# Counting outgoing edges on TensorE: the one-hots stored as [pair of columns, value, two], compared with numbers written twice

**Profiler page.** One profiled execution on the slowest core, in us unless ns is written; L12 is line 12 of the kernel. 1 busy time (PEld: TensorE's weight loads), 2 busy tenths in 40 slices (PEclk: granted clock), 3 DMA queues, 4 the chain that ended last, 5 costly groups with the idle time before them and its releaser, 6 DMA issues. The chain is left out here.

```text
span 5696.9 us, 103950 instructions
## 1 busy us (share of the span) xinstructions
PE 4532.4 (80%) x22391; PEld 3568.8 (63%) x22391; DVE 3783.9 (66%) x11700; ACT 1946.3 (34%) x6091; POOL 3599.6 (63%) x3930
## 2 busy tenths in 40 slices
PE   4577877786599996777777776676666799999998
PEld 3455555565399995555555554454333688888887
DVE  7846666667712126655555556666776799999997
ACT  1052222222022222422222252221000777777774
POOL 0147777776166661477777747777776377777771
PEclk9998899988799998999889988888777899999998
DMA  6045555554299996455555536666554388888884
GB/s 184 24 114 147 149 150 150 150 153 114 70 341 340 337 337 165 117 147 150 150 152 151 153 109 197 202 201 195 161 161 153 110 260 259 259 260 260 259 259 99
DMA packets 688908, 1046.77 MB, mean 184 GB/s; under 512 B 210427, under 2 KB 532825, under 8 KB 687664
## 3 DMA queue, kind: packets, MB, share of 16 engines
q0 software_dynamic: 174048, 461.21, 29.6%
q1 hardware_dynamic: 270449, 411.16, 22.7%
q10 hardware_dynamic: 243904, 168.82, 9.6%
HBM read 809.10 MB, written 237.32 MB: 184 GB/s over the span
## 5 line engine op out<-in xcount | busy, mean ns | idle before, releaser
L847 POOL DMA_INDIRECT agg_msg<-table,src_c x2346 | 2224.7, 948 | 714.3 <-issue 692.7
L955 PE MATMUL bank<-agg_msg,agg_hot 128*125 x4992 | 1667.0, 447 | 728.6 <-SPq L1050 529.7
L955 PEld LDWEIGHTS bank<-agg_msg,agg_hot 128*125 128x125 f32 x4992 | 1003.4, 216 | 1296.3 <-issue 1138.2
L873 DVE TENSOR_TENSOR acc<-acc,bank 125x256 f32 x2496 | 1048.6, 420 | 738.6 <-PE bank L955 713.5
L1932 POOL DMA_INDIRECT tp_src<-table,tp_idx x832 | 805.9, 969 | 299.2 <-issue 250.3
L1946 ACT ACTIVATE tp_hots<-tp_hot,tp_weight 128x125 f32<-128x125 f32 x2496 | 813.8, 390 | 276.7 <-PE bank L1963 235.4
L855 DVE TENSOR_SCALAR agg_hot<-iota_i,dst_p 128x126 f32<-128x126 f32 x2496 | 775.3, 312 | 52.9 <-PEq L1110 29.2
L1963 PEld LDWEIGHTS bank<-tp_msg,tp_hots 128*125 128x125 f32 x4992 | 679.8, 189 | 47.6
L1963 PE MATMUL bank<-tp_msg,tp_hots 128*125 128x128 f32 x4992 | 684.6, 274 | 0.0
L1997 DVE TENSOR_TENSOR acc<-acc,bank 125x512 f32 x832 | 612.7, 736 | 2.6 <-issue 1.3
L983 ACT ACTIVATE agg_made<-bank,agg_made 128x128 f32<-128x128 f32 x786 | 289.0, 368 | 858.9 <-PE bank L935 812.8
(11 more groups left out here) (365 smaller groups left out, 5624.2 us busy)
## 6 DMA issues: line engine op xcount, KB each, us to landing
tp_weight<-edge_rows SPq DMA_DIRECT2D x832, 130.0 KB
edge_rows<-agg_made ACTq DMA_DIRECT2D x262, 390.0 KB, 3.6
acc<-in_L_w_laid_dram SPq DMA_DIRECT2D x162, 512.0 KB
acc<-in_L_gnn_w_dram SPq DMA_DIRECT2D x162, 512.0 KB
kept_hots<-acc ACTq DMA_DIRECT2D x208, 252.0 KB, 2.8
tp_hot<-kept_hots SPq DMA_DIRECT2D x208, 252.0 KB
agg_msg<-table,src_c POOLq DMA_INDIRECT x2346, 3.0
table<-tab_out SPq DMA_DIRECT2D x40, 560.0 KB
```

What stands on the lines that cost most here:

```text
L847: pool.indirect_dma_start(out=msg[:, c % RING_C, 0:D], out_offset=None, in_=table[:, :], in_offset=bass.IndirectOffsetOnAxis(ap=net.src_c[ ...
L873: dve.tensor_tensor(row, row, bank[0:P, 0:D], ALU.add).then_inc(s_add, 1)
L955: pe.matmul(net.bank[w % BANKS][0:P, 0:sums], hot[w % HOTS][:, 0:P], node_row(msg, slots[w]), start=True, stop=True).then_inc(s_sum, 1)
```

**Starting point.**

| what | before |
|---|---|
| time, median of 3 (lowest to highest) | 5718.02 us (5711.95 to 5721.78) |
| profiled execution's own time | 5698.77 us |
| its span | 5696.9 us |
| mean granted TensorE clock | 0.914 |
| PE / PEld busy | 4532.4 / 3568.8 us |
| DVE / ACT / POOL busy | 3783.9 / 1946.3 / 3599.6 us |
| one-hot comparisons (L508, L510) | 200 instructions |
| matmuls of the count (L555) | 800 |

**Task.**

```python
src = jax.random.randint(..., (100000,), 0, 6250, jnp.int32)

def _forward(feats, ..., src, dst):
    n = feats.shape[0]
    ones = jnp.ones((src.shape[0],), feats.dtype)
    deg_out = jnp.clip(jax.ops.segment_sum(ones, src, num_segments=n), 1.0)
    ...
    h = feats * jax.lax.rsqrt(deg_out)[:, None]
    ...
```

**Change tried.** The number table iota_bf holds every number twice, next to each other. The one-hots are laid out as [4 pairs of columns, value, 2] in place of [8 columns, value]. Both comparison operands then have two adjacent elements innermost: the ids of the two columns of a pair, repeated over the values, and a number with its copy, repeated over the pairs. The sizes of both instructions stay 125x1000 and 125x400. A matmul reads its weights and its moving operand at every second element.

```diff
--- before.py
+++ after.py
@@ -299,9 +299,9 @@
         middles, signs, s_sign = ph.sb("middles", [P, T]), ph.sb("signs", [P, T]), ph.sem("sign")
         s_float = ph.sem("float")
         tiles_bf, lanes_bf = ph.sb("tiles_bf", [P, EC], BF16), ph.sb("lanes_bf", [P, EC], BF16)
-        iota_bf = ph.sb("iota_bf", [P, P], BF16)
-        lane_hot = [ph.sb(f"lane_hot{k}", [P, COLS, P], BF16) for k in (0, 1)]
-        tile_hot = [ph.sb(f"tile_hot{k}", [P, COLS, T], BF16) for k in (0, 1)]
+        iota_bf = ph.sb("iota_bf", [P, P, 2], BF16)
+        lane_hot = [ph.sb(f"lane_hot{k}", [P, COLS // 2, P, 2], BF16) for k in (0, 1)]
+        tile_hot = [ph.sb(f"tile_hot{k}", [P, COLS // 2, T, 2], BF16) for k in (0, 1)]
         zero_bf = ph.sb("zero_bf", [P, P], BF16)
         CLEAR = 20
         zero, s_clear = ph.sb("zero", [P, CLEAR * D]), ph.sem("clear")
@@ -410,7 +410,7 @@
                 step = Chain(dve, s_step)
                 dve.memset(zero_bf[:, :], 0.0).then_inc(s_zero, 1)
                 dve.wait_ge(s_const, 9)
-                dve.tensor_copy(iota_bf[:, :], net.iota_i[0:P, 0:P])
+                dve.tensor_copy(iota_bf[:, :, :], bc(net.iota_i[0:P, 0:P], 2, [P, P, 2]))
                 dve.tensor_scalar(middles[:, :], net.iota_i[0:P, 0:T], float(P), float(P) - 0.5, ALU.mult,
                                   ALU.add).then_inc(s_float, 1)
                 step(dve.tensor_scalar(bounds[:, :], net.iota_i[0:P, 0:T], float(P), float(P), ALU.mult, ALU.add))
@@ -500,15 +500,19 @@
                 split_node(step, dve, ids[0], tiles, lanes, whole)
                 dve.tensor_copy(tiles_bf[:, :], tiles)
                 step(dve.tensor_copy(lanes_bf[:, :], lanes))
+
+                def one_hots(hot, of, cols, size):
+                    pairs = of[:, cols].rearrange("p (c two) -> p c two", two=2)
+                    return dve.tensor_tensor(hot[:, :, :, :], bc(pairs, 2, [P, COLS // 2, size, 2]),
+                                             bc(iota_bf[:, 0:size, :], 1, [P, COLS // 2, size, 2]), ALU.is_equal)
+
                 with dve.Fori(0, EC // COLS // 2) as g:
                     for k in (0, 1):
 
                         dve.wait_ge(s_used, 2 * g + 1 + k)
                         cols = ds(COLS * (2 * g + k), COLS)
-                        dve.tensor_tensor(lane_hot[k][:, :, :], bc(lanes_bf[:, cols], 2, [P, COLS, P]),
-                                          bc(iota_bf[:, :], 1, [P, COLS, P]), ALU.is_equal).then_inc(s_hot, 1)
-                        dve.tensor_tensor(tile_hot[k][:, :, :], bc(tiles_bf[:, cols], 2, [P, COLS, T]),
-                                          bc(iota_bf[:, 0:T], 1, [P, COLS, T]), ALU.is_equal).then_inc(s_hot, 1)
+                        one_hots(lane_hot[k], lanes_bf, cols, P).then_inc(s_hot, 1)
+                        one_hots(tile_hot[k], tiles_bf, cols, T).then_inc(s_hot, 1)
                 dve.wait_ge(s_hist, 1)
                 dve.tensor_scalar(net.deg_out[:, :], hist[0:P, 0:T], 1.0, None, ALU.max)
 
@@ -552,7 +556,7 @@
                     for k in (0, 1):
                         pe.wait_ge(s_hot, 4 * g + 2 + 2 * k)
                         for j in range(COLS):
-                            mm = pe.matmul(hist[0:P, 0:T], lane_hot[k][:, j, :], tile_hot[k][:, j, :],
+                            mm = pe.matmul(hist[0:P, 0:T], lane_hot[k][:, j // 2, :, j % 2], tile_hot[k][:, j // 2, :, j % 2],
                                            start=False, stop=False, skip_group_check=True)
                         mm.then_inc(s_used, 1)
                 pe.matmul(hist[0:P, 0:T], zero_bf[:, :], zero_bf[:, 0:T], start=False, stop=True,
```

**Outcome.** Faster: a run takes 0.84% less time than it did.

| what | before | after |
|---|---|---|
| time, median of 4 | 5717.4 us (5711.95 to 5721.78) | 5668.01 us (5665.69 to 5675.4) |
| ratio after / before | | 0.9916, 95% interval 0.9899 to 0.9933 |
| span of the profiled execution | 5696.9 us | 5662.9 us |
| DVE busy | 3783.9 us | 3713.6 us |
| PE busy | 4532.4 us | 4538.3 us |

The medians are 49.4 us apart; by the interval of the ratio the gain lies between 38 and 58 us. These are the groups of instructions of the loop after the change (busy, mean ns | idle before); both comparisons now come from one helper, L506, and the matmul is L559. They answer to the earlier trace rows.

The account below looks back on a forecast made before the run. VectorE was taken to bound the count's loop; at two elements a cycle, with two buffers limiting turns to about 1.1 us, the loop takes 108 us: 5718 - 52 = 5666 us, between 5642 and 5694.

Parts of the forecast that it names:

- VectorE bounds the stage: Count's loop, 159.8 us: VectorE busy 159.67 us with nothing beside it, so its gain should reach the end nearly whole.
- 721 and 409 ns: Count's loop: forecast times of the 1000- and 400-element comparisons at two elements a cycle, from 1241 and 617 ns.
- the old fixed part of 200 ns: Comparisons in the count's loop: about 200 ns each on top of 1.04 ns an element.
- the 0.73 us saved: Count's loop: VectorE's forecast saving per turn, from 1.6 us to 0.87 us.
- 73 us: Count's loop: VectorE's forecast saving over 100 turns, of which 52 us were expected to come.
- two handovers: Count's loop: 0.05 us each, with VectorE's turn 1.0 and matmuls 1.05 giving at least 2.15 us for two turns.
- the 108 forecast: Count's loop after the change: 108 us at about 1.1 us a turn, saving 52 us.
- The strided reads: TensorE's matmuls in the count's loop: slower reads of every second element, say 0.04 us a matmul, would give some 5682 us.

**Why the prediction was right.**

The forecast was 5666 us, between 5642 and 5694; measured were 5668.01 us.

**The main cause.** VectorE needs half the time for each bf16 element once both inputs have adjacent elements innermost, with an output that is adjacent as well. The comparisons fell from 1241 to 675 ns (1000 elements) and from 617 to 357 ns (400 elements); by the difference of the two sizes, (675 - 357) / 600 = 0.53 ns an element against (1241 - 617) / 600 = 1.04. With the number table written once and all else of the change kept, they took 1230 and 606 ns and the kernel 5716.39 us, as before (ratio 0.9999, interval 0.9984 to 1.0014). So one repeated input is enough to lose it: there it was the number, in the kernel before it was the id that was read with a step of 0, and both ran at 1.04 ns an element. That the output must be adjacent for two elements a cycle isn't shown by a run, because a scattered output has a larger price of its own (4837 ns for 1000 elements, with both inputs adjacent). The Trainium skill, "Vector Engine (DVE) Microarchitecture Reference", section 5.1, gives two elements a cycle for 2-byte types where all inputs and the output have an innermost step of 1 and an innermost dimension of more than one element. The trace agrees for an innermost dimension of just two, repeated by a step of 0 outside of it: 0.53 ns an element.

**What bounds the stage.** The prediction said that VectorE bounds the stage that counts the edges and that nothing runs beside it, so that a gain there reaches the end whole. The loop's end came 49.5 us earlier (250.47 to 200.95 us) and the medians fell by 49.4 us (5717.4 to 5668.01). That they agree to a tenth is luck: the interval of the ratio allows 38 to 58 us. With four buffers of each one-hot in place of two the loop's end came 72.7 us and the median 75.4 us earlier.

**The comparisons' new time.** Forecast were 721 and 409 ns, half the time an element (0.52 ns) and the old fixed part of 200 ns kept; measured are 675 and 357. The half was right and the fixed part too large: 675 - 530 = 145 ns. The 200 ns came from a mean over the loop before, in which the recorded durations grow from 1.20 to 1.29 us; the first ones hold 1.20 - 1.04 = 0.16 us, about what is left now. This had no weight, because successive instructions overlap and the forecast took the 0.73 us saved off the distance of the starts, 1.60 us. By the starts a turn of VectorE without waits is 0.87 us (measured with four buffers), exactly the forecast.

**Why only 50 of 73 us.** VectorE alone gained 0.73 us in each of 100 turns. The prediction argued that two buffers can't turn over faster than one turn of VectorE (1.0 us), its 8 matmuls (1.05) and two handovers (0.05 each): 2.15 us for two turns. Measured: 2.20 us, made of 0.95 us (start of lane_hot to end of tile_hot), 0.05 to TensorE's start, 1.05 of matmuls, and 0.15 back to VectorE. So the way back was estimated 0.10 too short and the turn of VectorE 0.05 too long. The 0.15 is rough, for the ends of matmuls are modelled, and it lies at the start of a round of VectorE's loop, so it isn't known how much of it is the handover. That made 110 us of loop for the 108 forecast. That the two buffers set this pace was shown by giving the loop four: a turn fell to 0.87 us, the loop's end came 23.2 us earlier still, and the kernel took 5639.36 us (ratio to before 0.9867, interval 0.9843 to 0.9891).

**The strided reads.** The prediction left 16 us for the chance that TensorE reads every second element more slowly. It doesn't: with contiguous reads of the same buffers (which mixes the columns, but keeps number and size of all instructions) 16 matmuls took 1.92 us, as with the strided ones, and the ratio to before was 0.9908 (0.9882 to 0.9933) against 0.9916. The Trainium skill, "SBUF — State Buffer", in its section on the DMA port swizzle, says that bf16 can be strided up to 8 elements for free; the step of 2 agrees, with 1.92 us either way.

**Where the profiles mislead.** The two profiled spans are only 34.0 us apart, which would suggest that a third of the gain was given back later. But the profiled execution before, at 5698.77 us, was 18.6 us quicker than its kernel's median, and the one after only 2.3 us. 12.4 us of the missing gain lie in the stage that chooses experts, which ran with TensorE at a granted clock of 0.87 in its first 60 us in the profile before, and at 0.50 in the profile after. With the loop's old length restored (the number table written once), the same stage ran at 0.50 too and took 196.8 us, so the shorter loop isn't what lowers its clock. That the stage gets either clock within one kernel isn't seen, since each kernel has one profile. But the medians over several executions, and not two single spans, say what the change is worth.

**What to carry to other kernels.**

For a bf16 comparison of two broadcast operands, give each operand two adjacent elements innermost (here by writing the constant table twice and taking two columns together) and put the output in the same order; TensorE read every second element of it at no cost that could be measured. When a producer gets faster, add its time, the consumer's and both handovers, and divide by the number of buffers (here 2.20 / 2 = 1.10 us): where that is more than either engine's own turn (0.87 us), more buffers are the next gain. Don't pay for adjacent inputs with scattered 2-byte writes, which made this kernel 462 us slower: look at the innermost step of the output first.

**What the runs showed of the hardware that was not expected.**

- **Scattered 2-byte writes by VectorE are far dearer than adjacent ones.** With consecutive results 125 (or 50) bf16 elements apart, a comparison of 1000 elements took 4837 ns and one of 400 took 2138 ns: (4837 - 2138) / 600 = 4.5 ns an element, 4.3 times the 1.04 ns of the adjacent write, and the kernel took 6176.45 us. The inputs made no difference: 4816 and 2119 ns with the number table read by a step of 0. Whether it is the distance of consecutive results or the alternation between two rows was not tried.
- **The same stage is granted one of two mean clocks, from profile to profile.** In the stage that chooses experts, the same instructions in all kernels, the first 60 us ran at 0.87 in two of seven profiles (the kernel before, and the one with scattered writes and the number table written once: stage 185.3 and 185.6 us) and at 0.50 in five (among them the changed kernel and the one with only the table written once, 197.7 and 196.8 us; the other three 196.1 to 198.1 us). In the 20 us ahead of it the clock was 0.85 and 0.97 in the first two, 0.91 to 0.95 in the five, so the level before the stage doesn't tell which comes. The mean clock of a whole execution also varies within one kernel: 0.903 to 0.917 in 13 executions of the kernel before, 0.904 to 0.918 in 10 of the one with only the table written once. What picks the level stays open.
- **Durations of a VectorE instruction can move without a change of its pace.** In the loop before, the comparisons of lane_hot grew steadily from 1.20 us at its start to 1.29 at its end, while turns started 1.60 us apart throughout (89.55 and 91.15 us, 245.86 and 247.45 us). In the changed loop they stayed at 0.67 to 0.68 us. Why they grow stays open. Pace is to be read from starts. The first two of them in the loop before:

```profile
89.55 1.20 DVE L508 TENSOR_TENSOR prep_lane_hot<-prep_lanes_bf,prep_iota_bf 125x1000 bf16<-125x1000 bf16 x1 [0.35 <-DVE prep_lanes_bf L502]
91.15 1.19 DVE L508 TENSOR_TENSOR prep_lane_hot<-prep_lanes_bf,prep_iota_bf 125x1000 bf16<-125x1000 bf16 x1
```
